# A new order at the end of the attention heads, and a gate signalled batch by batch, in a fused cross-attention, attention and mixture-of-experts block

## The diff under test

SyncE issues the FiLM biases ahead of `load_ctx(3)`. GpSimd's `fractions(3)` drops its wait for a mask; `powers(q)` gets one, for the mask of the head that the following `add_head` adds; `gains(0)` moves ahead of `add_head(14)`. ScalarE does the first text norm ahead of the modulation columns, and `attended_rows(3)` and the copy of `CC` ahead of the filter's copy. TensorE does `attended_rows(3)` and `context_rows(3)` ahead of the filter's transposes, and `attended(3)` ahead of the spectra. At the gate the logits alternate between banks 6 and 7, `lg_ps` and `probs` count single batches, ScalarE's sigmoid of batch b - 2 follows the copy of batch b, and TensorE waits for the sigmoid that frees a bank.

```diff
--- before.py
+++ after.py
@@ -342,11 +342,11 @@
             load(B_IN, I["b_in"].partition_broadcast(P), "ld_vin")
             eng.wait_ge(S_["s_ps"], GC * NPH)
             load(WV[:, :, :], I["Wv"].rearrange("(k p) n -> p k n", p=P), "ld_wv")
-            eng.wait_ge(S_["cc_ps"], 3)
-            load_ctx(3)
             eng.wait_ge(S_["steps"], 4)
             for v, a in ((BFI, "b_film_in"), (BFO, "b_film_out")):
                 load(v.rearrange("p a b -> p (a b)"), I[a].partition_broadcast(P), "ld_bf")
+            eng.wait_ge(S_["cc_ps"], 3)
+            load_ctx(3)
             eng.wait_ge(S_["masked"], NT - 2)
             for k in range(2):
                 load(WFO[k], I["W_film_out"][k * P:(k + 1) * P, :], "ld_wfo")
@@ -437,7 +437,7 @@
             def fractions(q):
 
                 eng.wait_ge(S_["whole"], q + 1)
-                if q:
+                if 1 <= q < 3:
                     eng.wait_ge(S_["masked"], XH * q + 1)
                 eng.tensor_tensor(ZA, ZA, MA, ALU.subtract).then_inc(S_["frac"], 1)
                 for half in (slice(0, LB // 2), slice(LB // 2, LB)):
@@ -458,6 +458,7 @@
 
             def powers(q):
 
+                eng.wait_ge(S_["masked"], XH * q + 3)
                 eng.wait_ge(S_["swap"], 32 * (q + 1))
                 a1, a2 = (v[:, q * P:(q + 1) * P].unsqueeze(2).broadcast_to([P, P, LA]) for v in (A1, A2))
                 link(eng.tensor_tensor(PM, PM, a1, ALU.mult))
@@ -526,14 +527,14 @@
                 q, k = divmod(i, 4)
                 if k == 0 and 1 <= q < 4:
                     powers(q - 1)
+                if i == NT:
+                    eng.wait_ge(S_["ld_vin"], 32)
+                    gains(0)
                 add_head(i - 2)
                 if k == 2 and 1 <= q < 4:
                     fractions(q)
                 if k == 3 and q < 4:
                     magnitudes(q)
-                if i == NT:
-                    eng.wait_ge(S_["ld_vin"], 32)
-                    gains(0)
             for b in range(1, B):
                 gains(b)
             eng.wait_ge(S_["gate"], 4)
@@ -749,25 +750,33 @@
                     if q >= 2:
                         attended(q - 2)
 
-            eng.wait_ge(S_["masked"], NT - 4)
+            def text_norm(b):
+
+                eng.activation(XL[:, b, :], XT[:, b, :], ACT.Identity, bias=NB2[:, b:b + 1],
+                               scale=RS2[:, b:b + 1]).then_inc(S_["xn"], 1)
+
+            eng.wait_ge(S_["nb"], 1)
+            eng.wait_ge(S_["masked"], NT - 3)
+            text_norm(0)
             for k in range(KD):
                 eng.wait_ge(S_["ct_ps"], k + 1)
                 eng.activation(CTT[:, k, 0:3 * T], PS[:, k, 0:3 * T], ACT.Copy, scale=MG[:, 0:1])\
                    .then_inc(S_["ct_sb"], 1)
-            eng.wait_ge(S_["nb"], 1)
-            eng.wait_ge(S_["masked"], NT - 3)
-            for b in range(B):
-                eng.activation(XL[:, b, :], XT[:, b, :], ACT.Identity, bias=NB2[:, b:b + 1],
-                               scale=RS2[:, b:b + 1]).then_inc(S_["xn"], 1)
+            for b in range(1, B):
+                text_norm(b)
             eng.wait_ge(S_["ld_bf"], 32)
             for v in (BFI, BFO):
                 eng.activation(v[:, 0, :], v[:, 0, :], ACT.Identity, bias=c("one"), scale=MG[:, 0:1])\
                    .then_inc(S_["gate"], 1)
                 eng.activation(v[:, 1, :], v[:, 1, :], ACT.Copy, scale=MG[:, 0:1]).then_inc(S_["gate"], 1)
+            attended_rows(3, range(4))
+            eng.wait_ge(S_["cc_ps"], B)
+            eng.activation(CC[:, :], PS[:, 6, 0:DV], ACT.Copy, scale=TM[:, 3:B]).then_inc(S_["cc_sb"], 1)
             eng.wait_ge(S_["kt2_ps"], 1)
             eng.activation(KTD[:, :], PS[:, 5, :], ACT.Copy).then_inc(S_["ktd"], 1)
-            attended_rows(3, range(4))
-            attended(3)
+            eng.wait_ge(S_["cct_ps"], B)
+            eng.activation(CCT[:, :, 3 * T:B * T], PS[:, 6, 0:DV].rearrange("p (a b) -> p a b", b=P),
+                           ACT.Copy).then_inc(S_["cct_sb"], 1)
             eng.wait_ge(S_["spec_ps"], 1)
             for dst, bank in ((KA, 4), (KP, 5), (KB, 7)):
                 eng.activation(dst[:, :], PS[:, bank, :], ACT.Copy).then_inc(S_["spec"], 1)
@@ -842,13 +851,17 @@
                     projected(9 + 2 * u)
             row_reciprocals(3)
             eng.preload_act_table_set("sigmoid_and_others")
+            def chances(b):
+
+                eng.wait_ge(S_["lg_ps"], b + 1)
+                eng.activation(PR[:, b, :], PS[:, 6 + b % 2, 0:E], ACT.Sigmoid).then_inc(S_["probs"], 1)
+
             for b in range(B):
                 columns(b, 4 + b % 2, "tm_ps", "tm_sb")
-            eng.wait_ge(S_["lg_ps"], 1)
-            eng.activation(PR[:, 0:3, :], PS[:, 6, 0:3 * E].rearrange("p (a b) -> p a b", b=E), ACT.Sigmoid)\
-               .then_inc(S_["probs"], 1)
-            eng.wait_ge(S_["lg_ps"], 2)
-            eng.activation(PR[:, 3, :], PS[:, 7, 0:E], ACT.Sigmoid).then_inc(S_["probs"], 1)
+                if b >= 2:
+                    chances(b - 2)
+            chances(2)
+            chances(3)
             for j in range(2):
                 eng.wait_ge(S_["first_ps"], j + 1)
                 eng.activation(XET[:, 2 * j:2 * j + 2, 0:FIRST], PS[:, j, 0:2 * FIRST]
@@ -1145,7 +1158,7 @@
             normal(X, B - 1, n, done="xl")
 
             for b in range(B):
-                eng.wait_ge(S_["probs"], 1 + b // 3)
+                eng.wait_ge(S_["probs"], b + 1)
                 link(eng.max(V8[:, b, :], PR[:, b, :]))
                 link(eng.max_index(I8[:, b, :], V8[:, b, :], PR[:, b, :]))
                 if b >= 2:
@@ -1423,17 +1436,17 @@
             lags(3)
             film_in(0)
             transform(0)
+            attended_rows(3, range(4))
+            context_rows(3)
             eng.wait_ge(S_["kraw"], 1)
             for k in range(KD):
                 last = tr(PS[:, 5, k * P:(k + 1) * P], KRAW[:, k, :])
             last.then_inc(S_["kt2_ps"], 1)
+            attended(3)
             eng.wait_ge(S_["ktd"], 1)
-            attended_rows(3, range(4))
-            context_rows(3)
             for m, bank in (("fxa", 4), ("fkp", 5), ("fkb", 7)):
                 last = mm(PS[:, bank, :], c(m), KTD[:, :], start=True, stop=True)
             last.then_inc(S_["spec_ps"], 1)
-            attended(3)
             film_in(1)
             eng.wait_ge(S_["cct_sb"], B)
             eng.wait_ge(S_["spec"], 3)
@@ -1597,18 +1610,20 @@
             def gate(b):
 
                 eng.wait_ge(S_["tm_sb"], b + 1)
+                if b >= 2:
+                    eng.wait_ge(S_["probs"], b - 1)
                 for k in range(KD):
-                    last = mm(PS[:, 6 + b // 3, b % 3 * E:(b % 3 + 1) * E], TT[:, k, b * T:(b + 1) * T], GWT[:, k, :],
+                    last = mm(PS[:, 6 + b % 2, 0:E], TT[:, k, b * T:(b + 1) * T], GWT[:, k, :],
                               start=k == 0, stop=k == KD - 1)
-                return last
+                last.then_inc(S_["lg_ps"], 1)
 
             eng.wait_ge(S_["ld_small"], 16 * 7)
             for b in range(B):
                 if b >= 2:
                     gate(b - 2)
                 columns(b, 4 + b % 2, 2 * B, "tm_ps")
-            gate(2).then_inc(S_["lg_ps"], 1)
-            gate(3).then_inc(S_["lg_ps"], 1)
+            gate(2)
+            gate(3)
             eng.wait_ge(S_["pick"], 2)
             for b in range(B):
                 for j in range(b + 1):
```

## What the kernel has to compute

```python
def _L0_xattn_ref(x_text, x_vision, ...):
    scores = einsum('bthd,bghd->bhtg', Q, K) / sqrt(DH)        # 4 heads, 128 x 2048
    topv, topi = top_k(scores, 32)
    attn = zeros_like(scores).at[bi, hi, ti, topi].set(softmax(topv))
    c_t = einsum('btg,bgd->btd', attn.mean(axis=1), x_vision @ Wv)
    x = layernorm(x_text, g_norm_in, b_norm_in)
    scale_in, shift_in = split(c_t @ W_film_in + b_film_in, 2)
    x = x * (1 + mod_gate * scale_in) + mod_gate * shift_in
    y = s4d(x, ...)                     # a long convolution: rfft(x) * rfft(K), irfft
    scale_out, shift_out = split(c_t @ W_film_out + b_film_out, 2)
    xt = x_text + y * (1 + mod_gate * scale_out) + mod_gate * shift_out
    xt = xt + gelu(layernorm(xt) @ W1 + b1) @ W2 + b2
    return layernorm(xt, g_norm_out, b_norm_out)

def _L0_ffn_ref(x, gate_w, w1, w2):
    probs = sigmoid(xf @ gate_w.T)                             # 16 experts
    top_vals, sel = top_k(probs, 2)
    ...                                 # rank in the expert, rows gathered, two layers, weighted sum

x = x + _L0_xattn_ref(layernorm(x), ...)
x = x + _L0_attn_ref(layernorm(x), ...)
x = x + _L0_ffn_ref(layernorm(x), ...)
```

## Where the time went without the edit

| | |
|---|---|
| median of 3 runs | 794.33 us (792.85 to 796.74) |
| profiled execution | 796.36 us, of which the span from first to last instruction is 794.6 us |
| TensorE matmul busy | 680.5 us, 86% of the span |
| VectorE busy | 377.6 us, 48% |
| ScalarE busy | 272.2 us, 34% |
| GpSimd busy | 224.0 us, 28% |
| granted TensorE clock, mean | 0.903 of full speed |

### Its profile

The page is one execution under the profiler, slowest core; times in us unless marked ns, Lnnn a source line. Parts: engine busy times, 40 slices in busy tenths (PEclk is TensorE's granted clock), DMA queues, the critical chain, the costliest instruction groups (busy, mean ns, idle before and its releaser), DMA issues.

```text
span 794.6 us, 10116 instructions
## 1 busy us (share of the span) xinstructions
PE 680.5 (86%) x3848; PEld 320.2 (40%) x3848; DVE 377.6 (48%) x1179; ACT 272.2 (34%) x580; POOL 224.0 (28%) x146
## 2 busy tenths in 40 slices
PE   4967569847467599998999999999789999999997
PEld 2323235324234255444444444545554333343343
DVE  5988879998995504663000532343672111011104
ACT  1857868869678120003110001444211011011010
POOL 2479767847745940000000100000130000000012
PEclk9877677978568789999999999999789999999999
DMA  9970320703608515005005005000958999999934
GB/s 300 293 262 30 106 81 19 247 1 105 253 0 284 140 42 210 1 0 212 0 0 212 0 0 212 1 1 1 369 191 306 382 369 348 369 374 375 380 88 129
DMA packets 63521, 132.94 MB, mean 167 GB/s; under 512 B 8368, under 2 KB 18544, under 8 KB 62960
## 3 DMA queue, kind: packets, MB, share of 16 engines
q1 hardware_dynamic: 59072, 122.91, 42.6%
q0 software_dynamic: 1920, 6.29, 2.7%
q10 hardware_dynamic: 2480, 3.08, 1.2%
HBM read 121.86 MB, written 8.32 MB: 164 GB/s over the span
## 4 chain that ended last, share of the span: by engine, by line
PE 64%; DVE 16%; ACT 9%; POOL 4%; issue 3%; DMA 2%; ACTq 0%; DVEq 0%; POOLq 0%
PE PS L1666 7%; PE PS L1641 7%; PE PS L1462 7%; PE PS L1482 7%; PE PS L1380 6%; PE PS L1234 5%; DVE KA L940 4%; PE PS L1499 4%; PE PS L1661 4%; PE PS L1646 3%; DVE AR L981 2%; PE PS L1284 2%; PE PS L1496 2%; DVE V L949 1%; PE PS L1310 1%
## 5 line engine op out<-in xcount | busy, mean ns | idle before, releaser
L415 POOL TENSOR_TENSOR RS<-VE,CST 128x1 f32<-128x1 f32 (+1 forms) x18 | 11.2, 622 | 273.2 <-DVE VE L903 270.9
L1267 PE MATMUL PS<-AR,WK 128*128 128x512 f32 x96 | 54.0, 718 | 17.1 <-DMA AR<-in_ctxT 17.1
L1284 PE MATMUL PS<-AR,QT 32*128 32x512 f32 x128 | 45.7, 800 | 26.5 <-ACT AR L599 23.2
L940 DVE MAX8 KA<-AR 128x8 f32<-128x64 f32 x512 | 66.4, 210 | 0.3
L1205 DVE COPY AR<-PS 128x512 f32<-128x512 f32 (+1 forms) x9 | 5.9, 669 | 124.3 <-PE PS L1234 124.3
L1666 PE MATMUL PS<-AR,TT 128*32 128x512 f32 x512 | 60.6, 592 | 1.1 <-issue 0.7
L566 POOL DMA_INDIRECT AR<-expert_rows,SLU x8 | 8.2, 1028 | 180.9 <-DMA expert_rows<-XT 178.7
L1462 PE MATMUL PS<-TT,AR 128*128 128x512 f32 (+2 forms) x144 | 55.5, 546 | 3.3 <-ACT TT L782 3.3
L1641 PE MATMUL PS<-AR 128*32 128x512 f32 x512 | 57.5, 594 | 0.6 <-ACT AR L854 0.6
L1380 PE MATMUL PS<-AR 128*128 128x512 f32 x128 | 56.1, 594 | 0.3 <-DVE XT L1106 0.3
L1482 PE MATMUL PS<-AR 128*128 128x512 f32 x128 | 55.5, 593 | 0.9 <-ACT AR L791 0.9
(11 more groups left out here) (288 smaller groups left out, 1206.4 us busy)
## 6 DMA issues: line engine op xcount, KB each, us to landing
AR<-in_w SPq DMA_DIRECT2D x32, 2048.0 KB, 12.4
AR<-in_ctxT SPq DMA_DIRECT2D x16, 768.0 KB, 8.1
AR<-in_ctx SPq DMA_DIRECT2D x16, 768.0 KB, 7.5
AR<-in_W SPq DMA_DIRECT2D x2, 4096.0 KB, 12.9
token_rows<-AR SPq DMA_DIRECT2D x1, 2560.0 KB, 10.6
X<-in_x SPq DMA_DIRECT2D x2, 1024.0 KB, 5.3
AR<-AR POOLq DMA_DIRECT2D x8, 256.0 KB, 3.7
AR<-in_W_film_in SPq DMA_DIRECT2D x4, 512.0 KB, 10.7
```

The lines of the kernel that those rows point to most:

```text
L940: last = eng.max(CAND[0][:, n, :], s[:, n * G // NCH:(n + 1) * G // NCH])
L1267: last = mm(PS[:, 4 + n % 2, :], WK[:, j, :], CXT[slot][:, j, :], start=j == 0, stop=j == KV - 1)
L1284: mm(PS[:, 2 * (k % 2) + j, :], QT[r, t], KT[b % 2][r, cols], start=True, stop=False)
```

## On the chip

The edit saved 1.5% of the run time.

The changed kernel takes 783.2 us (median; 781.76 to 784.74) beside 795.0 us (792.85 to 796.74) for the kernel before on the same chip: a ratio of 0.9853 [0.9819, 0.9887], 11.8 us less. The forecast was 782.5 us. Against the experiments I use the mean of the two, 0.9862; 0.001 is 0.8 us.

The account below looks back on a forecast made before the run. The chain of waits through POOL, DVE and PE at the end of the heads, and PE's wait at the gate, were taken as the bound; 4.0 + 7.2 + 0.65 = 11.85 off 794.33 gives 782.5 us, range 779.5 to 788.5.

Parts of the forecast that it names:

- part 1: Start of batches 1 and 2: POOL's `powers` waits for DVE's mask, so masks end earlier; 4.0 us gained.
- Rival (a): DVE is passed over at the boundary between `add_head` halves: -0.6 us instead of 4.0, total 787.1; chance 0.37.
- The row at 196.14: Profile row before: POOL started the first product of `powers(2)` although DVE's mask had already asked for 0.9 us.
- `fractions(3)`: Batch 3: dropping POOL's wait for a mask gains 0, at most 0.1 us, as DVE's mask holds POOL off anyway.
- Part 2: Before `last_powers`: with the context load behind the biases, the swapped halves land 4.2 us earlier; DVE waits 4 to 5 us.
- rival (c): SP's queue: the context lands after 275 and PE waits for it; landing at 290 gives about 797; chance 0.03.
- part 3: New order at the end of the heads: `attended_rows(3)` 8.1 us earlier, 0.85 lost later; net 7.2 us.
- the DMA part is worth little by itself: End of the heads: if the swapped halves still landed late, the last sum would come at 271.5 instead of 271.1.
- the row of work from 250.0: DVE's and POOL's port work to the last sum, added as one sequence: 21.2 us less some 0.1 of overlap, ending 271.1.
- The price behind `context_rows(3)`: Filter transposes and copies moved there delay `film_in(1)`: some 3.75 us instead of 2.9, 0.85 lost (0.3 to 1.5).
- Rival (b): End of the heads: PE runs at the lower clock level, losing 3 to 5 of 7.2 us; about 787 or 791; chance 0.10.
- Gate: Experts' choices on DVE: earlier sigmoids for batches 0 and 1 let the fourth batch start sooner; 0.65 us (0 to 1.0).

## Review

### Why the prediction was right, point by point

**Sum.** 11.85 us forecast, 11.8 by the times. By the traces it is 3.94 (part 1) + 8.4 (parts 2 and 3) + 0.60 (the gate) = 12.9; the interval of the times, 9.0 to 14.4 us, holds both. That the forecast meets the times to 0.05 us is luck: by the traces one term, the end of the heads, was 1.2 us too small.

**Part 1** was right in size and in both steps: 4.0 against 3.94, the first mask 3.10 us (3.2 forecast), the second 2.65 (2.7). Rival (a), that VectorE is passed over between the halves of `add_head`, has fallen: it would have shown over 4 us there, and only did so when the boundary was taken away (4.83). The row at 196.14 against which it was weighed is a boundary of another kind. The Trainium skill, SBUF — State Buffer, section "SBUF: two separate sides", has the one that starts first keep the shared ports for a whole instruction: the 4.83 us under an undivided sum agree. It does not say who comes next when one waits and the other has its next instruction ready, and there the runs, which decide, show both outcomes.

**`fractions(3)`**: 0 to 0.1 forecast, 0 found.

**Part 2**: the DMA step was right (3.3 us; VectorE waits 3.82 us and then 1.4 us more inside its first instruction, 2.64 instead of 1.23, for GpSimd's product; 4 to 5 us were forecast), and so was its cover: TensorE shows no wait for the context, which rival (c) needed. What it did delay is the filter's store (12.0 us instead of 6.6), harmless only because part 3 takes the filter off the path. What was mis-sized is "the DMA part is worth little by itself": 0.4 us forecast, 2.24 found at the last sum. Three terms make up the missing 1.84. The first, 1.0: the row of work from 250.0 was put at 21.1 us and took 20.1 (245.83, the end of the last step product, to 265.95), mostly because `gains(0)` cost VectorE only 0.94 + 1.0 us of its 2.6 and the second half of `modulate(0)` stretched `add_head(15)` by 0.2 instead of 0.4 (4.91 - 4.70). The second, 0.6: with the late swap the last sum came 19.2 us after the landing (248.40 to 267.62) instead of 18.6, because the gains did not fit into VectorE's wait: GpSimd had to wait for ScalarE's norm, and the second gain reached 0.94 us into `last_powers` (2.17 instead of 1.23). The third, 0.2, is a later landing (3.1 us behind the step product instead of 2.9).

**Part 3**: 7.2 forecast, 8.4 found. `attended_rows(3)` came 13.17 us earlier (279.18 to 266.01); without part 1's 3.94 and the 0.21 by which the zero differs it is 9.0 instead of 8.1, from the shorter row of work. Its way to `context_rows(3)` is 4.00 us instead of 4.46, the clock (0.57 granted in 266 to 270, 0.50 in 279 to 283.2 before). The price behind `context_rows(3)` was too small: 3.99 us from its end to `film_in(1)` (280.61 to 284.60) against 2.9 before, 1.09 instead of 0.85, within 0.3 to 1.5. `transform(0)` was said to fit narrowly in front of the last sum (270 against 271.1). It fits by 2.5 us, 1.8 of them because it ran at the higher level (1.98 us instead of 3.78, 1.00 granted in 261 to 264).

What the prediction did not see is that the parts don't add: it priced the new order with the new gains as one, and the forecast needed no more, but alone the order gives under 2 us, and without it the other edits would have stopped at the filter, 10.21 us of waiting.

**Rival (b)** has fallen: the granted clock is 1.00 in 270 to 284. In two experiments `context_rows(3)` did take 12.53 and 12.99 us, so it was a fair bound.

**Gate**: 0.65 forecast, 0.60 found. The profiled execution of after gained another 1.5 us there, which is not the edit: the clock was 0.96 in 553 to 557. It was 0.64 at the same place of the kernel before (565.55 to 569.55), 0.84 when the changed kernel was measured again (553.36 to 557.36), and 0.97 with the old gate in the kernel with the new order alone (562.8 to 566.8). The second `gate` took 0.96 us in the profiled execution of after and 1.49 us when the same program was measured again:

```profile
555.79 1.49 PE L1616 MATMUL PS<-GWT,TT 128*128 128x16 f32 x8
```

Over all traces, with either gate, it is between 0.96 and 1.73 us. That is part of why the profiled executions differ by more than the medians.

**Open.** Why GpSimd passes VectorE over between the last step product and `powers`, but not between the halves of `add_head`; it is not the broadcast operand, and a gap of 0.1 us ends it. Nor is it the length of the wait: 0.9 us was passed over there, while at the boundary between halves VectorE got in after 0.5 us (152.37 to 152.87, after) and after 1.5 us (269.02 to 270.51, before), though the second half was issued without a gap there too (152.82 and 270.46). And what `gains(0)` in front of `add_head(14)` is worth (0.5 us by the times, 4.2 by the trace).

### What to carry to other kernels

When two engines share a port, price the shared stretch as one row of work in which both engines' instructions are summed, and look at the boundaries between the other engine's instructions: a short gap or a split there can be worth as much as a wait, and a wait is only one way to make it. When several waits stand one behind the other, moving one away may give little until the next goes too, so price the edits together and say which wait is late next. A difference of two single profiled executions includes what the clock happens to do at places that the change does not touch; read each part at its own place.

### What the runs showed of the hardware that was not expected

A two-input VectorE operation that had waited for 0.9 us was passed over by GpSimd's next product at one boundary (5.02 us instead of 2.34), and let in at the same boundary when GpSimd paused for about 0.1 us (3.10). Under one GpSimd operation of 2048 columns it waited to the end (4.83), under two of 1024 it got in between (2.65). The filter's store of 256 KB took 12.0 us to land when it was issued behind the late context load, and 6.6 us with that load ahead of the biases. VectorE operations with an operand in PSUM in the same stretch kept their 0.68 to 0.69 us beside GpSimd's sums.
